# Softmax normalisation nine steps behind its eviction, scores in pairs, and another place for the first FFN tile

**Trace summary.** How to read it: one execution, slowest core, us unless ns; L and a number is a source line. 1 busy time by engine, 2 the same in 40 slices (tenths; PEclk the granted TensorE clock), 3 DMA queues, 4 the chain that set the end, 5 groups by cost and what they waited for, 6 DMA issues and landing times.

```text
span 1376.9 us, 16138 instructions; the slowest of 8 cores (1364.0 to 1376.9 us)
## 1 busy us (share of the span) xinstructions
PE 1176.2 (85%) x5446; PEld 439.5 (32%) x5446; DVE 904.7 (66%) x1791; ACT 586.3 (43%) x647; POOL 268.4 (19%) x368
## 2 busy tenths in 40 slices
PE   3678679888772778769999999999979999999997
PEld 0112112222110222223333333333434444444443
DVE  3466558767445898956465646564569797777864
ACT  3566569777762434325454545454301111111110
POOL 2023223444324211212121212111210000000000
PEclk9888889999876899979999999999999999999999
DMA  9988775367775988954243342412164533343212
GB/s 243 264 246 226 216 238 167 128 207 220 216 243 180 266 284 219 295 136 139 61 135 76 113 97 68 109 53 71 37 156 99 115 100 93 85 108 69 73 43 77
DMA packets 138863, 205.58 MB, mean 149 GB/s; under 512 B 94496, under 2 KB 95264, under 8 KB 138784
## 3 DMA queue, kind: packets, MB, share of 16 engines
q1 hardware_dynamic: 118032, 142.17, 36.1%
q0 software_dynamic: 20752, 62.38, 17.1%
HBM read 153.09 MB, written 33.69 MB: 136 GB/s over the span
## 4 chain that ended last, share of the span: by engine, by line
PE 56%; DMA 22%; DVE 13%; POOL 4%; issue 3%; SPq 0%; ACT 0%; POOLq 0%; DVEq 0%; ACTq 0%
PE ps L721 29%; PE ps L805 16%; PE ps L497 7%; DMA R<-U 6%; DMA RB<-rd_s 6%; PE ps L479 4%; DMA rd_s<-R 3%; DMA stage<-wd 3%; DVE asum L346 2%; DVE G L357 2%; DMA stage<-wu 1%; DMA XB<-x 1%; POOL AO L535 1%; POOL AO L532 1%; DMA stage<-xT 1%
## 5 line engine op out<-in xcount | busy, mean ns | idle before, releaser
L485 ACT ACTIVATE P<-ps 128x1024 bf16<-128x1024 f32 x512 | 494.2, 1032 | 343.4 <-PE ps L479 342.5
L497 PE MATMUL ps<-P,V 128*128 128x512 bf16 x1024 | 315.1, 406 | 47.5 <-DVE U L503 47.4
L721 PE MATMUL ps<-wgq,xqT 128*128 128x512 fp8e4 x1024 | 250.3, 385 | 26.7 <-DVE T L729 8.6
L721 PE MATMUL ps<-wuq,xqT 128*128 128x512 fp8e4 x1024 | 247.3, 381 | 13.3 <-DVE h L733 13.1
L727 ACT ACTIVATE T<-ps,tsc 128x512 f32<-128x512 f32 x128 | 88.0, 687 | 396.8 <-PE ps L721 324.5
L805 PE MATMUL ps<-wdq,hqT 128*128 128x512 fp8e4 x1024 | 233.5, 383 | 12.6 <-DVE wdq L363 10.7
L479 PE MATMUL ps<-Q,K 64*128 64x512 bf16 x1024 | 193.4, 409 | 1.0 <-ACT P L485 0.8
L721 PEld LDWEIGHTS ps<-wgq,xqT 128*128 128x128 bf16 x1024 | 99.6, 99 | 150.3 <-issue 37.2
L805 PEld LDWEIGHTS ps<-wdq,hqT 128*128 128x128 bf16 x1024 | 100.6, 98 | 139.2 <-issue 21.9
L721 PEld LDWEIGHTS ps<-wuq,xqT 128*128 128x128 bf16 x1024 | 99.9, 98 | 138.1 <-issue 21.0
L497 PEld LDWEIGHTS ps<-P,V 128*128 128x128 bf16 x1024 | 69.8, 99 | 206.1 <-issue 180.4
(11 more groups left out here) (83 smaller groups left out, 755.8 us busy)
## 6 DMA issues: line engine op xcount, KB each, us to landing
stage<-wu SPq DMA_DIRECT2D x64, 512.0 KB, 7.0
stage<-wd SPq DMA_DIRECT2D x64, 512.0 KB, 5.2
stage<-wg SPq DMA_DIRECT2D x48, 512.0 KB, 7.4
RB<-rd_s POOLq DMA_DIRECT2D x64, 128.0 KB, 3.4
XB<-x POOLq DMA_DIRECT2D x16, 512.0 KB, 4.2
XB<-bproj POOLq DMA_DIRECT2D x16, 512.0 KB, 5.8
xp_s<-XB SPq DMA_DIRECT2D x16, 512.0 KB, 2.6
Y<-xp_s SPq DMA_DIRECT2D x16, 512.0 KB, 4.0
```

The source lines that it names most:

```text
L485: exp_tok[i] = act.do(lambda e: e.activation(P_sb[i % 4][:, :], bank(sb, 2), AF.Exp, bias=-C0, scale=0.125), pv_tok.get(i - 4), t)
L497: t = pe.do(lambda e, h=h: e.matmul(bank(4 + h), V_sb[buf][:, kc, 64 * h:64 * h + 128], P_sb[i % 4][:, 512 * h:512 * h + 512], start=(kc = ...
L721: tp = pe.do(lambda e, ic=ic, w=w, bk=bk: e.matmul(bank(bk), xqT[b][:, ic, :], W_sb[w][:, 8 * q + ic, sl], start=(ic == 0), stop=(ic == 7) ...
```

**Old kernel.**

- median of 3 runs: 1377.26 us (1377.04 to 1381.21)
- the profiled execution: 1378.47 us; span 1376.9 us on the slowest core, 1364.0 to 1376.9 over the cores
- TensorE busy, share of the span: 1176.2 us, 85%
- VectorE: 904.7 us, 66%
- ScalarE: 586.3 us, 43%
- GpSimd: 268.4 us, 19%
- DMA: 205.58 MB, mean 149 GB/s

**Task.**

```python
qkv = grouped_linear(x, w_qkv, None)            # 8 groups of 128 channels
attn = softmax(einsum('bhnd,bhmd->bhnm', q * scale, k))   # 16 heads of 64
out = grouped_linear(einsum('bhnm,bhmd->bhnd', attn, v), w_proj, b_proj)
x = layernorm(x + out)
# _weight_quant: scale = 1/mean|w|, round to -1, 0, 1;  _act_quant: 127/max|row|
gate = silu(bitlinear(x, w_gate)); up = bitlinear(x, w_up)      # 1024 -> 4096
x = layernorm(x + bitlinear(gate * up, w_down))                  # 4096 -> 1024
```

**Modification.** The casts of three x tiles and the first weight loads are emitted behind the first units of q, k and v, and the first two score steps ahead of units k 1 and v 1. The first 256 steps are emitted two at a time (four score matmuls, then four with V), with credit 0.72 a step instead of 0.62 and up to two q, k, v units behind each pair. The reciprocal follows the copy by 9 steps instead of 3, and the multiplication the reciprocal by 9 (8 from unit 14 on, 4 from unit 17 on). The load of the attention output for tile 0 comes between the loads of x for tiles 0 and 1, that for tile 1 behind the first tile's work; tile 0 is projected after 10 steps instead of 26, and 284 steps instead of 292 are done before the FFN's sequence starts.

```diff
-    for n, (g, hf) in enumerate(first):
+
+    def cast_x(n):
+        g, hf = first[n]
         dst = xT_sb[:, g, 1024 * hf:1024 * hf + 1024]
...
+    for n in range(3):
+        cast_x(n)
...
-
-    load_more()
...
         U = U_sb[ub]
+        lag = 9 if u < 14 else 8 if u < 17 else 4
...
-            later.append((now[0] + 3, mult))
-        later.append((now[0] + 3, recip))
+            later.append((now[0] + lag, mult))
+        later.append((now[0] + lag, recip))
...
-        if i == 0:
-            emit_st(0)
-            emit_st(1)
...
-    for u_ in (("k", 0), ("q", 0), ("v", 0), ("k", 1), ("v", 1)):
+    for u_ in (("k", 0), ("q", 0), ("v", 0)):
         qkv_unit(0, *u_)
+    emit_st(0)
+    emit_st(1)
+    for u_ in (("k", 1), ("v", 1)):
+        qkv_unit(0, *u_)
+    for n in range(3, 6):
+        cast_x(n)
+    load_more()
     credit = [2.6]
...
-    for i in range(256):
+    def att_weights(pace):
+        att_steps(2)
+        credit[0] = min(credit[0] + 2 * pace, 3.0)
+        if credit[0] > 0:
+            weight_step(credit)
+
+    for i in range(0, 256, 2):
         P = i // 32
         if i % 32 == 8 and P + 1 < 8:
             units.extend(qkv_units(P + 1))
-        att_steps(1)
-        if units and (i < 8 or i % 2 == 1):
-            qkv_unit(*units.popleft())
-        credit[0] = min(credit[0] + 0.62, 3.0)
-        if credit[0] > 0:
-            weight_step(credit)
+        att_weights(0.72)
+        for _ in range(2 if i < 8 else 1):
+            if units:
+                qkv_unit(*units.popleft())
     assert not units
-
-    def att(n):
-        for _ in range(n):
-            att_steps(1)
-            credit[0] = min(credit[0] + 0.8, 3.0)
-            if credit[0] > 0:
-                weight_step(credit)
 
     xb_free[0], xb_free[1] = list(u_free[2]), list(u_free[3])
     load_tile(0)
+    att_weights(0.72)
+    load_at(0)
     load_tile(1)
-    att(16)
-    load_at(0)
-    load_at(1)
-    att(10)
+    for _ in range(4):
+        att_weights(0.72)
     proj_half(0, 0)
-    att(1)
+    att_weights(0.3)
     proj_half(0, 1)
-    for _ in range(9):
-        att(1)
-        bgstep(1.0)
+    for _ in range(8):
+        att_weights(0.2)
+        bgstep(1.6)
     while bg:
         bgstep(1.0)
+    load_at(1)
```

More of the change, by code:

```diff
@@ L240, in build @@
     t_first = t_xT[(5, 1)]
-    for n, (g, hf) in enumerate(first):
+    def cast_x(n):
+        g, hf = first[n]
         dst = xT_sb[:, g, 1024 * hf:1024 * hf + 1024]
         if n in (0, 3, 4):
-            t_xT[(g, hf)] = act.do(lambda e, n=n, dst=dst: e.copy(dst, stage[n][:, :]), t_xT[(g, hf)])
+            t_xT[(g, hf)] = act.do(lambda e: e.copy(dst, stage[n][:, :]), t_xT[(g, hf)])
         else:
-            t_xT[(g, hf)] = dve.do(lambda e, n=n, dst=dst: e.tensor_copy(dst, stage[n][:, :]),
-                                   t_xT[(g, hf)])
+            t_xT[(g, hf)] = dve.do(lambda e: e.tensor_copy(dst, stage[n][:, :]), t_xT[(g, hf)])
         stage_tok[n] = t_xT[(g, hf)]
+    for n in range(3):
+        cast_x(n)
     for g, n in ((3, 2), (6, 2), (1, 1)):
```

**Predicted.** The prediction took the first stage to be bound by the order on VectorE, not by TensorE or ScalarE. Gains of 50, 10 and 10 us made 70 us, or 1307; it said 1310 us, range 1280 to 1342.

**After the run.** New time over old: 0.9698, so faster.

The changed kernel took 1338.12 us (median, 1335.07 to 1400.99) beside 1378.4 us for the kernel before in the same session: ratio 0.9698, 95% interval 0.967 to 0.9725, 3% faster. The forecast was 1310 us, 1280 to 1342. The profiled execution took 1338.96 us. In the execution of 1400.99 us the cores of one die ran at a granted clock of 0.90 instead of 0.95; such slow executions, which the experiments have too, are left out of all ratios and of the ranges of times given there.

What follows compares the result with a forecast made beforehand.

Steps and rivals of the forecast that it cites:

- first stage, by the lag: From 40 to 400 us, the reciprocal nine steps behind the copy was to win 50 us.
- place of the first FFN tile: At the first FFN tile, with one load ahead of the attention output on GpSimd's queue, 10 us were to be won.
- weight work moved ahead: The higher pace moves 26 us of weight work ahead; 10 us were to be won from 550 to 600 us.
- behind the first down result: Behind the stretch from 550 to 600 us TensorE is full, and the gain won until then is kept.
- Nearly all of the 123.1 us of gather waits should vanish: From 40 to 400 us, VectorE's waits before 16 reciprocals nearly vanish: nine steps, 13.6 us, exceed the longest gather, 12.7.
- The raised pace of the weight work: Weight work rises from 0.62 to 0.72 a step, moving 26 us ahead; part of TensorE's wait becomes one for weight tiles.
- The way to slower that was named: VectorE stops for weight tiles as long as for gathers, attention output loads stretch: about 1390 us; chance of slower 0.06.

**Why the prediction was right in direction and range, with a gain 28 us too large.**

The main cause is the lag, the steps by which the reciprocal of the softmax denominators follows the copy of the attention output (U): nine instead of three. Before, VectorE stood still for 112.8 us of the 326 us between the first and the 16th copy of U, in front of reciprocals whose denominators had not yet been gathered. With the reciprocal nine steps behind the copy it stood still for 50.7 us, the same steps took 297 us, and TensorE's waits for evictions of K, U and V by VectorE fell from 76.7 to 37.6 us (40 to 400 us). With the lag alone the kernel ran at 0.9773 (0.9733 to 0.9812) of the time before, with everything but the lag at 1.0046 (1.0029 to 1.0064), with both at 0.9698 (0.967 to 0.9725). So what else was changed gains only with the lag: about 0.75 points of ratio. On one chip the kernel with the lag alone took 1352.6 to 1360.2 us, and the changed kernel with the first FFN tile at its old place 1341.1 to 1349.0.

Term by term, the forecast against the profile:

| term | forecast | measured |
|---|---|---|
| first stage, by the lag | 50 us | 31.3 us (16th copy, the end of the first 256 steps, 379.3 to 348.0); 34.4 us with the lag alone |
| place of the first FFN tile | 10 us | nothing: 0.9695 with the old place, 0.9698 with the new |
| weight work moved ahead | 10 us | 11.2 us (16th copy to the first result of the down projection, 221.0 to 209.8), a net figure |
| behind the first down result | 0 us | 3.0 us lost |
| sum | 70 us | 39.5 us of span, 40.3 us of median |

The range ended at 1342 us and was met with 4 us to spare.

The unit with the longest wait in the kernel before (start us, us, instruction, wait), on which the first point rests: its copy ended at 177.39 us, the gather of its denominators was issued at 178.94, and VectorE went on at 192.95.

```profile
176.11 1.28 DVE L503 COPY U<-ps 128x512 f32<-128x512 f32 x2
...
178.94 1.06 POOL L82 DMA_DIRECT2D R<-U  x2
...
192.95 0.20 DVE L524 RECIPROCAL R<-R 128x8 f32<-128x8 f32 x1 [12.71 <-DMA R<-U]
```

1. **"Nearly all of the 123.1 us of gather waits should vanish" failed, and with it the 50 us.** The argument was that nine steps of 1.5 us (13.6 us) exceed the longest wait (12.7 us), taken for the longest gather. Both sides of it were mis-read. The 12.7 us is only what was left to wait when VectorE had come to the reciprocal; from the end of the copy to the landing of its denominators it took 10.9 us before (median of the first 16 units) and 16.0 at the longest. In the unit of these rows it was 15.6 us, 177.39 to 192.95. And nine steps were not 13.6 us: in the changed kernel a step took 1.24 us (15 units of 16 steps in 297 us) and not 1.5, and VectorE came to the reciprocal 8.9 us behind the copy (median of 16; 3.0 before). The denominators landed 10.5 us behind the copy (median; 18.9 at the longest), so 50.7 us of waits remained. Had VectorE come 13.6 us behind each copy and the same gathers landed when they did, about 9 us would have remained (an estimate from these 16 units).
2. **The raised pace of the weight work was booked as a gain only.** That work is done by VectorE, which sets the rate of this very stage: 231.4 us of work instead of 203.6 between the same copies. About 20 of these 27.8 us are added work (20.7 us with a lag of three steps); the rest are the same instructions taking longer, as with the lag alone, where no work was added (211.8 us). The balance of the stage is -62.1 (gathers) + 8.1 (weight tiles) + 27.8 (work) = -26.2 of the 29 us by which it became shorter. What the added work cost depends on the lag: with three steps it made the stage 343 us long instead of 326, with nine steps 297 instead of 293, as the waits for gathers fell at the same time from 64.9 to 50.7 us. So the added work explains only some 3 of the 19 us by which the first term was missed; the other 16 were missed with the lag alone too.
3. **The place of the first tile was a mis-read wait.** The 17.3 us that TensorE waited for the attention output came back as two waits, 21.8 and 14.1 us: behind one load of x (8.6 us on GpSimd's queue) instead of two, but after 10 steps instead of 26. The first gate matmul comes 27 us sooner than with the old place, with eight steps fewer done, and the end is the same. A landmark that comes earlier by leaving work for later is no gain.
4. **The term for the weight work moved ahead came out at its size, in part by luck.** From 550 to 600 us VectorE was full before (47.74 of 50 us busy) and TensorE idle for 17.7; now VectorE is busy for 33.5 and TensorE for 46.5. With the lag alone the stretch from the 16th copy to the first down result became 11.2 us longer (232.2), and the rest of the change then took 22.4 us off it, so that 11.2 us are left, near the forecast 10, as the net of two effects. The stretch was also short with the tile at its old place (212.9 us) and with the lag back at three steps (213.5), which puts the 22.4 us on the paired steps, the pace and the start and not on the place. These three were not tried apart, so that the moved work alone paid them is not shown.
5. **Behind the first down result nothing was gained,** as forecast: the gain is 42.5 us there and 39.5 at the end.
6. **The way to slower that was named,** weight tiles holding VectorE as long as the gathers did, was there in kind: but their waits in the stage rose from 4.0 to 12.1 us, where 62.1 us more would have been needed to use up what the gathers gave.

Why 50.7 us of gather waits remain can be told in part. The DMA that gathers a unit's denominators stands on GpSimd's queue behind the round trip through DRAM of the reciprocal before, for which GpSimd waits 90.7 us in all from 40 to 400 us, and it is issued only after that. Take from each of the 8 waits the time by which its gather was issued behind its copy (1.3 to 10.1 us), and let it land as long after its issue as it did: about 24 of the 50.7 us are left, so by this estimate some 27 us are late issue and the rest late landing. Before, late issue was about 68 of the 123.1 us. Three further changes left the sum at 46.7 to 60.6 us, and by the same estimate late issue was most of it each time: stores of K, V and Q deferred by eight steps moved the lateness from odd units to even ones (60.6 us, nearly all late issue; ratio 0.9827), stores on another queue spread it (51.5 us in 12 waits, 41 of them late issue; ratio 0.9665, not separated from the change), and four more steps of lag left 46.7 us, all late issue, and put the wait in front of the next copy (0.9741). A gather on a queue of its own was not tried, so that it would remove these waits is not shown.

**What to carry to other kernels.**

When an instruction on an in-order engine waits, add up that engine's work and waits between two landmarks of the program: here they filled 320 of 326 us and 294 of 297, and so showed which engine set the rate. Before an instruction is moved back in the order, measure two times from the same event: when its data lands and when the engine will come to it. The wait alone, and a step time read from a slow stretch, promised 50 us where the lag alone gave 34. An instruction moved back must also keep clear of the next one that others wait for: nine steps of a period of 16 helped, 13 were not better. Of a stage that starts earlier, ask how much work it left for later before counting it as a gain.

**What was not expected of the hardware.**

The gathers of 2 KB landed later where the DMA engines were busier. Between the first and the 16th copy of U they took 4.5 us from issue to landing (median) in the kernel before, with the DMA engines 0.71 busy, and 6.6 us in the changed one, with 0.85; with the lag put back to three steps it was 4.7 us at 0.73, and in the other kernels tried 5.9 to 7.2 us at 0.81 to 0.86. Whether the load or the moved order made them late was not separated. Behind the 16th copy they took 1.6 and 1.7 us. The rows of the kernel before and of the changed one (count, size, median us to landing):

```profile
R<-U POOLq DMA_DIRECT2D x30, 2.0 KB, 4.5
...
R<-U POOLq DMA_DIRECT2D x30, 2.0 KB, 6.6
```

Taking 1280 KB of stores from ahead of them on their queue changed which of them made VectorE wait, and did not lower the sum of the waits: 50.7 us in 8 with the stores ahead, 60.6 in 9 with the stores deferred, 51.5 in 12 with the stores on another queue.

VectorE's instructions that round the weights took longer beside a multiplication of GpSimd: in the first stage of the changed kernel the 19 that overlapped one took 1.28 us on average and 1.82 at the longest, the 109 others 0.72 and 0.85. With the reciprocal nine steps behind the copy more of them met one than before (19 of 128 against 10 of 103).
